# Chain blocks joined to value and row-sum products, one selection for the first matrix per step, five kept blocks

**Profile.** The page is one execution under the profiler, slowest core; times in us unless marked ns, Lnnn a source line. Parts: engine busy times, 40 slices in busy tenths (PEclk is TensorE's granted clock), DMA queues, the critical chain, the costliest instruction groups (busy, mean ns, idle before and its releaser), DMA issues.

```text
span 661.5 us, 9200 instructions; the slowest of 8 cores (639.0 to 661.5 us)
## 1 busy us (share of the span) xinstructions
PE 556.3 (84%) x3597; PEld 305.4 (46%) x3597; DVE 304.8 (46%) x606; ACT 193.4 (29%) x317; POOL 222.0 (34%) x149
## 2 busy tenths in 40 slices
PE   3598697896899999959979979899989987799960
PEld 2565354453667677713333434233333421158960
DVE  5762321332202334205584635556575501565997
ACT  4450202201312110012233425344143543343310
POOL 3501201101100000012726355476528382742454
PEclk9798897989999999968998958999599978699985
DMA  8999999999999999798839989799399969994103
GB/s 242 312 337 335 308 330 290 293 317 302 307 289 259 344 338 301 245 268 277 285 83 284 282 302 286 226 328 332 108 287 347 322 240 319 341 344 175 64 1 127
DMA packets 30748, 178.23 MB, mean 269 GB/s; under 512 B 4080, under 2 KB 4976, under 8 KB 11760
## 3 DMA queue, kind: packets, MB, share of 16 engines
q1 hardware_dynamic: 30448, 177.56, 84.1%
q10 hardware_dynamic: 256, 0.07, 0.0%
HBM read 169.16 MB, written 8.39 MB: 268 GB/s over the span
## 4 chain that ended last, share of the span: by engine, by line
PE 55%; DMA 16%; DVE 12%; issue 7%; POOL 5%; ACT 3%; SPq 0%; DVEq 0%; ACTq 0%; POOLq 0%
PE pb L1057 18%; PE cp L1153 17%; DMA ring<-in_chain_w 11%; PE pa L1071 6%; PE pb L1115 5%; PE pb L1082 4%; DMA xs<-in_x 2%; POOL acc L598 2%; PE tp L1164 2%; DVE junk L896 1%; DVE mxa L903 1%; DMA kept<-in_x 1%; POOL rstd L609 1%; PE pb L1096 1%; DMA qs<-mt 1%
## 5 line engine op out<-in xcount | busy, mean ns | idle before, releaser
L790 ACT ACTIVATE pr<-pb 128x512 f32<-128x512 f32 (+1 forms) x160 | 86.0, 555 | 164.3 <-PE pb L1115 94.4
L598 POOL TENSOR_TENSOR acc<-acc,pr 128x1536 f32<-128x1536 f32 (+5 forms) x48 | 102.9, 2144 | 17.5 <-ACT pr L790 14.4
L896 DVE CUSTOM_DVE_ANT_0 junk<-pa,mask_q 128x256 bf16<-128x256 f32 (+1 forms) x128 | 67.2, 555 | 87.3 <-PE pa L1071 81.3
L1153 PE MATMUL cp<-ring,t_in 128*1 128x512 f32 x576 | 83.5, 654 | 14.0 <-DMA ring<-in_chain_w 9.7
L1057 PEld LDWEIGHTS pb<-hl,xt 128*128 128x128 f32 x576 | 71.3, 190 | 27.1 <-issue 23.4
L1057 PE MATMUL pb<-xt,hl 128*128 128x512 f32 x288 | 81.6, 431 | 0.6 <-DVE xt L860 0.6
L1115 PE MATMUL pb<-qs,ks 97*128 97x512 f32 (+1 forms) x160 | 74.2, 477 | 7.6 <-DMA qs<-mt 6.0
L1057 PE MATMUL pb<-hl,xt 128*128 128x256 f32 x576 | 77.8, 288 | 2.5 <-DVE rt L882 1.7
L1071 PE MATMUL pa<-ks,qs 96*128 96x512 f32 (+1 forms) x192 | 72.6, 426 | 7.4 <-DVE mxa L896 4.0
L1153 PE MATMUL cp<-ring,h_in 128*1 128x512 f32 x416 | 61.3, 669 | 16.5 <-DMA ring<-in_chain_w 16.5
L1057 PEld LDWEIGHTS pb<-xt,hl 128*128 128x128 f32 x288 | 56.3, 205 | 35.8 <-issue 24.6
(11 more groups left out here) (115 smaller groups left out, 534.4 us busy)
## 6 DMA issues: line engine op xcount, KB each, us to landing
ring<-in_chain_w SPq DMA_DIRECT2D x124, 1024.0 KB, 11.1
raw<-in_main_w SPq DMA_DIRECT2D x10, 1024.0 KB, 11.8
qs<-q_scratch SPq DMA_DIRECT2D x24, 256.0 KB, 10.0
kept<-in_x SPq DMA_DIRECT2D x8, 512.0 KB, 6.9
q_scratch<-r SPq DMA_DIRECT2D x8, 512.0 KB, 14.1
raw_o<-in_main_w SPq DMA_DIRECT2D x4, 1024.0 KB, 11.3
kept<-in_chain_w SPq DMA_DIRECT2D x3, 1024.0 KB, 13.4
k_scratch<-r SPq DMA_DIRECT2D x4, 512.0 KB, 14.8
```

The source lines that it names most:

```text
L598: nc.gpsimd.tensor_tensor(acc[:, :, SUB * j:OWN], acc[:, :, SUB * j:OWN], piece(j), ALU.add).then_inc(add_done, 1)
L790: nc.scalar.activation(piece(j)[:, :, c0:c0 + w], st[n % len(st)][:, 0:REP * w] .rearrange("p (h t) -> p h t", h=REP), ACT.Exp, scale=SCAL ...
L896: last = nc.vector.tensor_tensor_reduce(out=junk[:, k % 2, n * w:(n + 1) * w], in0=at_, in1=mask_q[:, 512 - w:512], scale=1.0, scalar=3 * ...
L1153: last = nc.tensor.matmul(cp[r:r + 1, :], lhs(kh * PARTS + part), place[:, kh, nb * 512:(nb + 1) * 512], start=start, stop=stop)
```

**Timings so far.**

| what | value |
|---|---|
| median of 3 runs | 661.31 us |
| profiled execution, span of its slowest core | 661.5 us |
| spans of all cores | 639.0 to 661.5 us |
| TensorE matmuls busy | 556.3 us (84%) |
| TensorE weight loads busy | 305.4 us (46%) |
| VectorE / ScalarE / GpSimd busy | 304.8 / 193.4 / 222.0 us |
| moved by DMA | 178.23 MB, mean 269 GB/s |
| ring waits of TensorE for chain weights | 26.2 us in 13 waits |

**Computes.**

```python
xn = _layernorm(x, axis=-1)
s = attention(xn)       # rope, 32 query heads, 8 key/value heads of 32, causal softmax, @ wo.T
# g = silu(ffn(xn)); inside ffn:
x_norm = layer_norm(x, in_gamma, in_beta)
thought = x_norm[:, -1, :] @ agg_w + agg_b          # one row of 1024 per batch
for _ in range(4):                                   # K_STEPS
    t = layer_norm(thought, pn_gamma, pn_beta)
    t = gelu(t @ d1_w + d1_b)                        # 1024 -> 4096
    thought = thought + (t @ d2_w + d2_b)            # 4096 -> 1024
broadcast = (thought @ bc_w + bc_b)[:, None, :]
gate = sigmoid(x @ gate_w + gate_b)
out = layer_norm(x + gate * broadcast, out_gamma, out_beta)
# result: x + s * g
```

**Patch.** All 16 blocks of d1_w of a step now add up in the same PSUM rows: each product has four weight columns instead of one, of which one holds the vector and the others zeros (`t_pad`), so that the part c of the matrix lands in row r + c. One copy and one selection per step follow instead of four. Five blocks of d2_w are kept instead of three; they are loaded just before their first use and no longer at the end of the x slots. In the s slots, the chain's blocks are now put beside a value or row-sum product, or two together, and they come ahead of the products for the row maxima. The constants of the duration model change too.

```diff
-PARTS, RING, KEEP = KT // 2, 4, 3
+PARTS, RING, KEEP, LUMP = KT // 2, 4, 5, 2
 for _step in range(STEPS):
     GROUPS += [[(name, _step + 2)] for name in ("mean", "var", "norm")]
-    _before = []
     for _c in range(CH):
-        _new = _bursts(1 + _c)
-        GROUPS += [_before + _new[0]] + _new[1:]
-        _before = [_sel("d1", _c)]
-    GROUPS.append(_before)
+        for _part in range(PARTS):
+            GROUPS.append([_burst(1 + _c, None, _part, (_c, _part) == (0, 0), (_c, _part) == (CH - 1, PARTS - 1))])
+    GROUPS.append([_sel("d1", _step)])
...
+        beside = s in PV_AT or s in SUMS_AT
+        tiled = not half and beside if kind == "s" else True
+        switched = kind == "s" and beside
...
+            if left > 60 and burst:
+                if not tiled:
+                    break
+                run = 0
+                while run < len(todo) and todo[run][-1][0] == "burst":
+                    run += 1
+                    if run >= LUMP or run == len(todo) or BURSTS[todo[run - 1][-1][1]][4]:
+                        break
+                lump = 1 if switched else run
+                then = now
+                for g in todo[:lump]:
+                    if ready_at(g, last if g is group else then, last_burst if g is group else then) > then:
+                        break
+                    then += BURST_US
+                else:
+                    lump = 0
+                if lump:
+                    break
...
+        t_pad, h_in = sb("t_pad", [P, KT, 2 * CH - 1]), sb("h_in", [P, CH * KT])
+        t_in = t_pad[:, :, CH - 1]
...
                 if slot == ("x", NJ - 1):
 
                     sp.wait_ge(tr_done, 2 * NJ)
-                    for b in range(KEEP):
-                        load_burst(list(KEPT)[b])
...
                         load_burst(RING_BURSTS[RING_NO[n] + RING])
+                        if RING_BURSTS[RING_NO[n] + RING] == BEFORE_KEPT:
+                            for b in range(KEEP):
+                                load_burst(FIRST_KEPT + b)
...
-                            lhs = lambda k: t_in[:, k:k + 1]
+                            rows, lhs = 1, lambda k: t_in[:, k:k + 1]
+                            if PARTS <= block_ < PARTS * (1 + CH):
+
+                                c = block_ // PARTS - 1
+                                rows, lhs = CH, lambda k: t_pad[:, k, CH - 1 - c:2 * CH - 1 - c]
...
-                                last = nc.tensor.matmul(cp[r:r + 1, :], lhs(kh * PARTS + part),
+                                last = nc.tensor.matmul(cp[r:r + rows, :], lhs(kh * PARTS + part),
                                                         place[:, kh, nb * 512:(nb + 1) * 512],
                                                         start=start, stop=stop)
...
                         for c in range(4):
-                            last = nc.tensor.matmul(tp[:, 0:KT].rearrange("p (n c) -> p c n", n=2)[:, c, :],
-                                                    fsb[:, c * P:(c + 1) * P], picks[:, :, 0], start=True, stop=True)
+                            if SELS[n][0] == "d1":
+                                columns_, which = tp[:, 0:CH * KT].rearrange("p (h n c) -> p c h n", h=CH, n=2)[:, c], picks_h[:]
+                            else:
+                                columns_, which = tp[:, 0:KT].rearrange("p (n c) -> p c n", n=2)[:, c, :], picks[:, :, 0]
+                            last = nc.tensor.matmul(columns_, fsb[:, c * P:(c + 1) * P], which, start=True, stop=True)
...
                     scores(*slot[1:])
+                if kind == "s":
+                    chain(s, 0)
+                    pv_of(s)
+                    if s in SUMS_AT:
+                        prob_sums(SUMS_AT[s])
                 for n, (g, k) in enumerate(MX_AT.get(s, [])):
-                    if n == 1 and kind == "s":
-
-                        chain(s, 0)
-                        pv_of(s)
...
-                if kind == "s" and len(MX_AT.get(s, [])) < 2:
-                    chain(s, 0)
-                if kind != "s" or len(MX_AT.get(s, [])) < 2:
+                if kind != "s":
                     pv_of(s)
...
-    nc = _bacc.Bacc("TRN2", target_bir_lowering=False)
+    nc = _bacc.Bacc("TRN2", target_bir_lowering=False, dynamic_dma_scratch_size=256)
```

More of the change, by code:

```diff
@@ L151 @@
         SUM_OF[_b] = len(SUM_OF)
-SLOT_US = {"x": 3.2, "k": 3.0, "q": 2.9, "v": 2.5, "g": 2.7, "s": 0.95, "tail": 0.3, "o": 2.6, "o7": 1.3}
-START_US, BURST_US, LOAD_US, AFTER_US, LOAD_DELAY_US, SLACK_US, FIRST_LOAD_US = (
-    8.0, 1.1, 2.95, {"mean": 1.3, "var": 1.0, "norm": 1.3, "sel": 2.4, "burst": 1.2, "next": 0.0, "gelu": 4.0, "bc": 2.5}, 2.0, 2.0, 22.0)
+PV_AT, FIRST_PV = {}, 7
+for _g in range(KV):
+    for _j in range(NJ):
+        _s = A_SLOTS + _g * NST + max(LAST_UNIT[_j] + 2, FIRST_PV + _j)
+        PV_AT.setdefault(_s, []).append((_g, _j))
+ADD_AT = {A_SLOTS + g * NST + LAST_UNIT[j] + 1: (g, j) for g in range(KV) for j in range(1, NJ)}
+Y_AT, SUMS_AT, COPY_AT, NORM_AT, HIGH_AT, LOW_AT = (
+    {A_SLOTS + (g + 1) * NST + (n if g < KV - 1 else last): g for g in range(KV)}
+    for n, last in ((2, 2), (4, 3), (5, 4), (10, 5), (12, 6), (13, 7)))
+FIRST_KEPT = min(KEPT)
+BEFORE_KEPT = FIRST_KEPT - 1
+LOADS = [b for b in range(NB) if b in RING_NO or b < FIRST_KEPT + KEEP]
+SLOT_US = {"x": 3.2, "k": 3.0, "q": 2.9, "v": 2.5, "g": 2.7, "s": 0.92, "tail": 0.3, "o": 2.6, "o7": 1.3}
+START_US, BURST_US, TILED_US, LOAD_US, AFTER_US, LOAD_DELAY_US, SLACK_US, FIRST_LOAD_US = (
+    8.0, 0.9, 0.35, 3.05, {"mean": 1.3, "var": 1.0, "norm": 1.3, "sel": 2.4, "burst": 1.2, "next": 0.0, "gelu": 4.0, "bc": 2.5}, 2.0, 1.0, 22.0)
 OTHER_LOADS = {"x": 0.5, "k": 0.25, "q": 0.25, "v": 0.25, "g": 0.15, "s": 0.15, "tail": 0.1, "o": 0.1, "o7": 0.1}
@@ L164, in place_chain, with ask, ready_at @@
     chain = [([], []) for _ in SLOTS]
-    now, last, last_burst, used, loaded = START_US, 0.0, -1.0, [], [FIRST_LOAD_US + LOAD_US * n for n in range(RING)]
+    now, last, last_burst, taken, landed = START_US, 0.0, -1.0, [], {}
     todo = list(GROUPS)
+    def ask():
+        while len(landed) < len(LOADS):
+            b = LOADS[len(landed)]
+            asked = 0.0
+            if b in RING_NO and RING_NO[b] >= RING:
+                if RING_NO[b] - RING >= len(taken):
+                    return
+                asked = taken[RING_NO[b] - RING] + LOAD_DELAY_US
+            before = landed[LOADS[len(landed) - 1]] if landed else FIRST_LOAD_US
+            landed[b] = max(before, asked) + LOAD_US
+    def ready_at(group, last, last_burst):
+        kind, n = group[-1]
+        after = group[0][0]
+        if kind == "burst":
+            if last == last_burst:
+                after = "next"
+            elif BURSTS[n][1] is not None:
+                after = "gelu"
+            return max(last + AFTER_US[after], landed.get(n, 1e9) + SLACK_US if n in LOADS else 0.0)
+        return last + AFTER_US[after]
     halves = [(s, half) for s, slot in enumerate(SLOTS[:CHAIN_SLOTS]) for half in range(2) if half or slot[0] in HALVED]
-    for n, (s, half) in enumerate(halves):
+    ask()
+    for k, (s, half) in enumerate(halves):
         kind = SLOTS[s][0]
@@ L171, in place_chain @@
         now += time
-        loaded = [t + time * OTHER_LOADS[kind] if t > now else t for t in loaded]
-        left = len(halves) - n
-        while todo:
[L175 to L185, removed]
-                break
-            group = todo.pop(0)
+        for b in landed:
+            if landed[b] > now:
+                landed[b] += time * OTHER_LOADS[kind]
+        beside = s in PV_AT or s in SUMS_AT
+        tiled = not half and beside if kind == "s" else True
+        switched = kind == "s" and beside
+        left = len(halves) - k
+        while todo:
+            group = todo[0]
+            if group[0][0] == "bc" and s < FIRST_BC:
+                break
+            burst = group[-1][0] == "burst"
+            if left > 60 and burst:
[16 more added lines that the diff above has]
+                    break
+            elif now < ready_at(group, last, last_burst) and 1 < left > len(todo):
+                break
+            todo.pop(0)
             chain[s][half].extend(group)
@@ L191, in place_chain @@
             if burst:
[L192 to L197, removed]
+                if not switched:
+                    now += TILED_US
+                    switched = True
+                last_burst = last = now
+                if group[-1][1] in RING_NO:
+                    taken.append(now)
+                    ask()
     assert not todo, len(todo)
@@ L228 @@
     TURN_AT[_s] = _g
[L232 to L242, removed]
 RECIP_PARTS = 4
@@ L279, in wait, with build_kernel @@
         engine.wait_ge(sem, value)
-def build_kernel(nc, x, x_last, chain_w, main_w, cols, d1_b, gate_b, bc_b, out_g, out_b, rope, masks, pick, out):
+def build_kernel(nc, x, x_last, chain_w, main_w, cols, d1_b, gate_b, bc_b, out_g, out_b, rope, masks, pick, pick_h, out):
```

(66 more changed lines are left out.)

**Estimate beforehand.** The prediction took TensorE to bound the kernel after 260 us and transfers before. Gains of 14, 6 and 8 us (28 us) less 7 us taken back gave 661 - 21 = 640 us, range 622 to 657.

**Outcome.** The kernel now needs 1.9% more time.

The changed kernel takes 675.68 us (median of 4 runs, 671.46 to 679.59) against 662.17 us for the kernel before in the same rounds: ratio 1.0187, 95% interval 1.0137 to 1.0237. In some executions the cores of one die show a lower granted clock and the time is longer; ratios here compare only executions without that, medians include every run, so the two can differ a little, and a kernel with only two such executions gets no ratio.

The account below looks back on a forecast made before the run.

Parts of the forecast that it names:

- the premise that work taken from TensorE counts after 260 us: Attention stage: TensorE busy 62 of 70 us, DMA share down to 0.79, so removed TensorE work counts there, hardly before.
- the term for the selections: Twelve of 21 selections go, about 1.5 us each; nine outside the transfer-bound first step count, saving about 14 us.
- 28 us of gains: Sum of savings claimed: 14 us from fewer selections, 6 us from fewer switches, 8 us from fewer megabytes.
- 58 us as the time for which blocks wait for the ring: Whole run: chain blocks were said to wait 58 us for the ring, cited for the 8 us saving.
- The term for the switches: Attention stage, some 80 chain blocks: some 0.25 us per switch beside score products; joining blocks saves 6 us.
- The term for fewer megabytes: After the first step, six fewer megabytes cross, 20 us of transfer time; counted as 8 us saved.
- The 7 us taken back: Loss set against the gains: paired blocks await the later transfer, and the bigger selection's wait is no longer hidden.
- strongest way to slower: Stricter placing delays chain, bc and output stage; new ring waits halve the clock: near 670 us, 0.07 for over 1% slower.

**Why the prediction was wrong.**

The prediction was 640 us, with 622 to 657 as its range and 0.83 for faster; measured were 675.68 us, slower by 1.9%.

**The main cause.** The end of this kernel hangs on the slot of bc, the last product of the recurrent chain, and on the element-wise work that the fixed order puts behind it. On all eight cores of each kernel the distance from the last bc product to the end is the same to 0.2 us: 59.4 to 59.6 us in the kernel before and 53.9 to 54.0 us in the changed one, where more of VectorE's work stands ahead of bc (its last scaling of x starts at 605.99 us before and at 571.7 us after). The change moved bc from 602.0 to 615.7 us (core 3 of either profile); 13.7 us later, less the 5.6 us by which the work behind it is shorter, make the 8.1 us by which the end moved, from 661.5 to 669.6 us. The last score product came 35.0 us earlier and the last output product 3.6 us earlier, and neither helped. VectorE stood idle ahead of the bc product for 15.86 us instead of 3.77. With the two bc products and what is tied to them held back in the kernel before, to the slot that they have in the changed one, the ratio was 1.0183 (1.0110 to 1.0255), that of the whole change being 1.0187, and 53.9 us lay between the last bc product and the end there too. With the changed kernel's placing freed again, bc was back in its old slot, at 606.7 us, and the ratio was 1.0025 (0.9989 to 1.0061).

**Why bc was late.** In the stage of the scores, blocks of the chain's weights (1 MB each, loaded through a ring of four buffers) were allowed only beside a value or row-sum product, and the first of these comes seven slots into the stage. TensorE started no block between 279.0 and 300.5 us, the ring stayed full, and the DMA share fell to 0.62 between 282 and 330 us (0.88 before). Ahead of it, between 100 and 150 us, it was 0.84 instead of 0.99. By 330 us the chain was eleven blocks (57 instead of 68) and 9.6 MB behind. From there to 580 us the transfers caught up by 3.0 MB (285 instead of 273 GB/s over 250 us). The other 6.6 MB are about what five kept blocks save in the whole run, so the saving was used up by the delay; that is worked out from the windows, and no run isolates it. The plan, which is worked out when the kernel is built and fixes the order on every engine, left twenty blocks for the time behind the score stage, instead of four, one between two stretches of output products, and bc moved from slot 222 to 229. With the pairs given up and the rule kept, fifteen blocks were left there, bc was in slot 225, and the ratio was still 1.0123 (1.0045 to 1.0202). So both the rule and the pairs put bc later in the plan; which of them costs more time is not shown.

**The step that failed first** was the premise that work taken from TensorE counts after 260 us, because TensorE is busy for 62 of 70 us and the DMA share is only 0.79. A share below 1 was read as transfers with room to spare. But the chain asks for its next block only when a buffer comes free, and TensorE takes its work in a fixed order, so that it waits for a block that is late. With the merged sums alone, every block and bc in its old slot, TensorE was busy for 14.5 us less on the slowest core and waited 14.8 us more for the ring (8.1 us less and 13.2 us more between the medians of the eight cores), at a ratio of 0.9963 (0.9924 to 1.0002). So the term for the selections, 14 us, was near the mark as work and worth nearly nothing in time. With the placing free and all the rest of the change in place, what the forecast had as 28 us of gains (6 of them from the joined blocks, which this kernel gives up) came to a ratio of 1.0025, no gain at all.

The prediction also took 58 us as the time for which blocks wait for the ring. That row adds the waits of the matmuls and those of the weight loads ahead of them; the matmuls waited for 26.2 us, so there was less to win than it thought.

**The term for the switches**, 6 us, was not isolated. TensorE's busy time is 531.7 us with all of the change and 541.8 us with the merged sums alone, 10.1 us less (13.9 us between the medians of the eight cores); the kept blocks and the order within a slot differ as well. The median score product lasts 400 ns in the changed kernel instead of 494. It bought no time at the end. The Trainium skill, "TensorEngine Tiling (Array Packing)", section "Key Properties", states that a change of tiling mode drains TensorE. The trace before shows a cost at that place, though not what it consists of: a score product behind a chain block lasts 0.50 us, one behind a row-maximum product 0.40:

```profile
374.94 0.50 PE L1115 MATMUL pb<-qs,ks 97*128 97x512 f32 x1
375.28 0.40 PE L1071 MATMUL pa<-ks,qs 96*128 96x512 f32 x1
375.51 0.40 PE L1115 MATMUL pb<-qs,ks 97*128 97x512 f32 x1
```

**The term for fewer megabytes**, 8 us, brought no gain that the runs show: with five kept blocks alone 171.94 MB crossed instead of 178.23, and the two runs that can be compared took 666.57 and 673.13 us against a median of 667.34. The two extra loads, placed ahead of the ring's, came with scores that started 11.2 us later. In the changed kernel the five stand just before their first use, where TensorE waited 8.6 us for all of them.

**The 7 us taken back** for stricter placing was too small: between the kernel with free placing (ratio 1.0025) and the whole change (1.0187) lie 1.6 points, some 11 us. It looked at how long a pair waits, and not at where the chain's end lands. The larger error is the 28 us above. The prediction's own strongest way to slower had two parts, at 670 us and a chance of 0.07. The first, that the placing delays the chain so that bc and the output stage wait for it, is what happened (675.68 us). The second, new ring waits that keep the clock at half, did not: the ring waits were 25.6 us (26.2 before) and the granted clock of core 3 was 0.898 (0.900 before). The stage of scores did become 34.2 us shorter, but 29.2 us came back as longer output products (84.9 us instead of 55.7), into which the displaced blocks went.

**What was right:** 24.6 us less busy time of TensorE, 6.3 MB fewer. Both are facts about an engine and a queue, and neither is the end.

**What to carry to other kernels.**

Before a gain on a busy engine is counted, find the last piece of the serial chain and the work that must follow it, and ask where the change puts that piece: here bc and the 54 us behind it decided, and not TensorE's 84%. A distance to the end that is the same on all eight cores is a good sign that the right piece was found. In a ring of buffers, a rule that forbids its consumer to run for 20 us costs transfer time that a later saving in bytes must first repay. The plan of this kernel was changed by its rules and not by the work removed (with the merged sums alone bc kept its slot), so compare the planned slot of the last piece before and after.

**What was not expected of the hardware.**

- Work removed from TensorE came back as waits for transfers: with the merged sums alone 14.5 us less busy and 14.8 us more ring waits between the slowest cores, 8.1 us less and 13.2 us more between the medians of the eight.
- With blocks planned closer together (an s slot taken as 1.2 us instead of 0.92 in the plan) the score stage became longer, from 256.6 us (544.7 - 288.1) to 325.7 us (612.4 - 286.7), at granted clocks of 0.81 and 0.83 in the two windows shown of it.
- A block behind a ring wait can run at the lower of TensorE's two levels, 1.2 GHz. In the changed kernel eight matmuls of the same shape last 1.88 us at 582.93 us, after an idle 5.87 us and at a granted clock of 0.50 (582 to 584 us), and 1.04 us at 598.66 us, at a granted clock of 1.00 (598 to 600 us):

```profile
582.93 1.88 PE L1202 MATMUL cp<-ring,h_in 128*1 128x512 f32 x8 [5.87 <-DMA ring<-in_chain_w]
...
598.66 1.04 PE L1202 MATMUL cp<-ring,t_pad 128*1 128x512 f32 x8
```

- Four weight columns cost no more than one: a block's eight matmuls last 1.04 us with four columns (at 503.89 us) as with one (`h_in`, at 560.53 us), and the shortest single matmul is 589 ns with `t_pad` (mostly four columns) and with `h_in` (one):

```profile
503.89 1.04 PE L1202 MATMUL cp<-ring,t_pad 128*4 128x512 f32 x8
```

```profile
L1202 PE MATMUL cp<-ring,t_pad x576: 589/592/1061, 40.4 to 609.8; 128*4 128x512 f32 x171, 128*1 128x512 f32 x21
L1202 PE MATMUL cp<-ring,h_in x352: 589/591/1057, 139.6 to 588.3; 128*1 128x512 f32 x176
```
